# The softmax exponentials of three attention layers, kept in PSUM beside SBUF

## The edit

ScalarE now writes each chunk's exponentials twice: first into a new PSUM tile `exps`, from which VectorE's multiply (L1006) and rescaling (L1014) take their factor, and then the 4 rounds' exponentials into `wv` in SBUF, as before, where TensorE (and, in `att`, ScalarE's own multiplies) read them. The second write has a semaphore of its own, `exp_kept`, for which TensorE and ScalarE wait.

```diff
+        exps = m.ps("exps", [P, SLOTS, 512])
+        exps_of = lambda k: exps[:, k, 0:(ROUNDS + 1) * h].rearrange("p (r h) -> p r h", h=h)
...
                     dve.tensor_tensor(w[:, 0:dve_rounds, :, 0:dh], row[:, 0:dve_rounds, v0:v0 + D].rearrange("p r (h d) -> p r h d", d=dh),
-                                      w[:, 0:dve_rounds, :, dh:dh + 1].to_broadcast([P, dve_rounds, h, dh]), ALU.mult).then_inc(weighted, 1)
+                                      exps_of(k)[:, 0:dve_rounds, :].unsqueeze(3).to_broadcast([P, dve_rounds, h, dh]), ALU.mult).then_inc(weighted, 1)
...
-                    dve.tensor_tensor(a, a, wv[:, k, ROUNDS, :, dh:dh + 1].to_broadcast([P, h, av]), ALU.mult).then_inc(rescaled, 1)
+                    dve.tensor_tensor(a, a, exps_of(k)[:, ROUNDS, :].unsqueeze(2).to_broadcast([P, h, av]), ALU.mult).then_inc(rescaled, 1)
...
-                        act.activation(wv[:, k, :, :, dh], score[:, k, :, :], ACT.Exp).then_inc(exped, 1)
+                        act.activation(exps_of(k), score[:, k, :, :], ACT.Exp).then_inc(exped, 1)
+                        act.activation(wv[:, k, 0:ROUNDS, :, dh], score[:, k, 0:ROUNDS, :], ACT.Exp).then_inc(exp_kept, 1)
                         if act_rounds:
-                            act.wait_ge(exped, n)
+                            act.wait_ge(exp_kept, n)
...
                         pe.wait_ge(weighted, i * SLOTS + (k + 1 + SLOTS))
+                        pe.wait_ge(exp_kept, i * SLOTS + (k + 1))
```

More of the change, by code:

```diff
@@ L872, in attend @@
         (own_in, own_rest, chunk_ready, multiplied, summed, maxed, shifted, exped, weighted, act_weighted, peaked, kept, part_sum,
-         rescaled, added, state_set, normed, scattered, passed, biased, gelued, bias_in, tiles_in, den) = (
+         rescaled, added, state_set, normed, scattered, passed, biased, gelued, bias_in, tiles_in, den, exp_kept) = (
             m.sem(s) for s in ("own_in", "own_rest", "chunk_ready", "multiplied", "summed", "maxed", "shifted",
                                "exped", "weighted", "act_weighted", "peaked", "kept", "part_sum", "rescaled", "added", "state_set",
-                               "normed", "scattered", "passed", "biased", "gelued", "bias_in", "tiles_in", "den"))
+                               "normed", "scattered", "passed", "biased", "gelued", "bias_in", "tiles_in", "den", "exp_kept"))
         def blocks_of(eng):
```

## What the kernel has to compute

```python
# layer 1: 8 heads of 32, scores from queries and keys
s = jnp.einsum('edh,edh->eh', q[rows], k[cols])
m = jax.ops.segment_max(s, rows, num_segments=n)
e = jnp.exp(s - m[rows])
z = jax.ops.segment_sum(e, rows, num_segments=n)
attn = e / z[rows]
out = jax.ops.segment_sum(attn[:, None, :] * v[cols], rows, num_segments=n)
...
# layers 2 and 3: 4 heads of 64, scores from two sums per node
e = jax.nn.leaky_relu(alpha_s[src] + alpha_d[dst], 0.2)
m = jax.lax.stop_gradient(jax.ops.segment_max(e, dst, num_segments=n))
ex = jnp.exp(e - m[dst])
alpha = ex / jax.ops.segment_sum(ex, dst, num_segments=n)[dst]
out = jax.ops.segment_sum(h[src] * alpha[:, :, None], dst, num_segments=n)
```

## The kernel as it stood

| what | `att` (120 chunks) | `gt` (240 chunks, two layers) |
|---|---|---|
| GpSimd's gathers L923: busy, idle before them | 518.9 us, 148.5 us | 1005.0 us, 314.4 us |
| of that idle time, ended by nothing but the issue itself | 146.1 us | 300.1 us |
| VectorE's multiply of the rows L1006, mean | 686 ns | 1218 ns |
| VectorE's rescaling L1014 (all operands in SBUF), mean | 422 ns | 426 ns |
| VectorE's addition L1020 (one operand in PSUM), mean | 417 ns | 425 ns |
| ScalarE's exponential L1080, mean | 273 ns | 238 ns |
| idle time of ScalarE before L1080 | 217.3 us | 1218.6 us |

### One profiled run, no edit

One profiled execution on the slowest core, in us unless ns is written; L12 is line 12 of the kernel. 1 busy time (PEld: TensorE's weight loads), 2 busy tenths in 40 slices (PEclk: granted clock), 3 DMA queues, 4 the chain that ended last, 5 costly groups with the idle time before them and its releaser, 6 DMA issues. The chain is left out here.

```text
span 4381.6 us, 67039 instructions
## 1 busy us (share of the span) xinstructions
PE 2784.9 (64%) x15081; PEld 1949.2 (44%) x15082; DVE 2318.8 (53%) x6666; ACT 1480.1 (34%) x4461; POOL 1859.2 (42%) x1885
## 2 busy tenths in 40 slices
PE   6688868855455555465999533555554555555379
PEld 4642455213333333245999522333333333333367
DVE  8679867954678787243111143444444444445321
ACT  0369235942577777111444210111112011111134
POOL 1010011002777777200222337777774777776200
PEclk9889679978676676555999865777767767776589
DMA  0730065024666676202222124334442433433100
GB/s 10 173 96 0 3 147 122 0 66 150 181 191 194 186 201 184 65 12 69 66 82 74 50 75 94 100 101 100 100 100 61 101 101 101 100 101 84 60 26 17
DMA packets 269066, 410.40 MB, mean 94 GB/s; under 512 B 98505, under 2 KB 192427, under 8 KB 268889
## 3 DMA queue, kind: packets, MB, share of 16 engines
q0 software_dynamic: 98256, 295.59, 25.3%
q1 hardware_dynamic: 169036, 112.57, 10.1%
q10 hardware_dynamic: 1728, 1.72, 0.1%
HBM read 369.71 MB, written 40.02 MB: 94 GB/s over the span
## 5 line engine op out<-in xcount | busy, mean ns | idle before, releaser
L1103 PE MATMUL gt_part<-gt_wv,all_ident 128*128 128x260 f32 x1920 | 740.4, 552 | 643.2 <-DVE gt_wv L1006 643.2
L923 POOL DMA_INDIRECT gt_rows<-h_rows,gt_idx x960 | 1005.0, 1047 | 314.4 <-issue 300.1
L1103 PEld LDWEIGHTS gt_part<-gt_wv,all_ident 128*128 128x128 f32 x1920 | 500.8, 273 | 882.7 <-DVE gt_wv L1006 781.2
L1103 PE MATMUL att_part<-att_wv,all_ident 128*128 128x264 f32 x960 | 389.1, 574 | 338.3 <-ACT att_wv L1085 191.8
L923 POOL DMA_INDIRECT att_rows<-kv_rows,att_idx x480 | 518.9, 1081 | 148.5 <-issue 146.1
L1080 ACT ACTIVATE gt_wv<-gt_score 128x20 f32<-128x20 f32 x240 | 57.1, 238 | 1218.6 <-DVE gt_score L1000 1218.6
L1103 PEld LDWEIGHTS att_part<-att_wv,all_ident 128*128 128x128 f32 x960 | 257.9, 281 | 469.5 <-DVE att_wv L1006 326.9
L1085 ACT ACTIVATE att_wv<-att_rows,att_wv 128x32 f32<-128x32 f32 x1920 | 419.9, 308 | 3.9
L979 DVE TENSOR_TENSOR gt_prod<-gt_rows,gat_own 128x16 f32<-128x16 f32 x240 | 42.1, 175 | 576.3 <-SPq L901 552.9
L1006 DVE TENSOR_TENSOR gt_wv<-gt_rows,gt_wv 128x1024 f32<-128x1024 f32 x240 | 292.3, 1218 | 0.7 <-ACT gt_wv L1080 0.4
L1428 PE MATMUL ex_up<-ex_xe,ex_w 128*128 128x128 f32 x1760 | 208.5, 277 | 12.4 <-DVE ex_xe L1392 12.4
(11 more groups left out here) (462 smaller groups left out, 5337.0 us busy)
## 6 DMA issues: line engine op xcount, KB each, us to landing
ex_w<-in_W SPq DMA_DIRECT2D x16, 1024.0 KB, 7.9
gt_rows<-h_rows,gt_idx POOLq DMA_INDIRECT x960, 2.8
ixbs_parts_bc<-key_parts_s SPq DMA_DIRECT2D x14, 1024.0 KB
ixbs_parts_bc<-key_parts_s SPq DMA_DIRECT2D x28, 512.0 KB, 6.7
ixbd_parts_bc<-key_parts_d SPq DMA_DIRECT2D x14, 1024.0 KB
ixbd_parts_bc<-key_parts_d SPq DMA_DIRECT2D x28, 512.0 KB
att_rows<-kv_rows,att_idx POOLq DMA_INDIRECT x480, 3.8
y_rows<-ex_y POOLq DMA_DIRECT2D x55, 128.0 KB, 2.0
```

The lines of the kernel that those rows point to most:

```text
L923: pool.indirect_dma_start(out=rows[:, k, r, :], out_offset=None, in_=table, in_offset=bass.IndirectOffsetOnAxis(ap=idx[:, k, r:r + 1], axi ...
L1103: last = pe.matmul(part[:, k, 0:h * av], c.ident[:, :], wv[:, k, r, :, :].rearrange("p h f -> p (h f)"), start=(r == 0), stop=(r == ROUNDS ...
```

## A guess before measuring

The prediction took GpSimd's gathers to bound all three layers. From 4383 us it took 98 us in the graph attention layers and 17 us in the first attention layer, giving 4268 us, stated as 4270, range 4242 to 4310.

## Timing with the edit

Run time went down by 2.6%.

The kernel after the change takes 4265.26 us (median of 10 runs), against 4384.07 us for the kernel before (10 runs): a ratio of 0.9735, with a 95% interval of 0.9702 to 0.9768. The profiled execution took 4266.11 us, its span 4264.4 us.

The account below looks back on a forecast made before the run.

Parts of the forecast that it names:

- The first step: All three layers: GpSimd's gathers set the pace, idle before them almost all plain issue, about 0.3 us each.
- The 98 us: Graph attention layers: 960 gathers averaging 1.047 us, 0.10 above the undisturbed 0.945, were to lose all of this excess.
- The step that carried it: Graph attention layers: nearly all of the gathers' 98 us excess was due to the multiply L1006.
- The 17 us: First attention layer: the part of the 65 us excess on 480 gathers that was counted to go.
- the whole sum, 4268 us: Whole kernel: 4383 us less 98 and 17 us of gather time, rounded to a prediction of 4270 us.
- the score product hold a gather in nearly every chunk: First attention layer: L977, as long as the gathers' spacing of 1.25 us, still catches one gather in nearly every chunk.
- this product was the remainder: First attention layer: most of the gathers' 65 us excess belongs to score product L977, which keeps its SBUF operands.
- That VectorE's instructions would not get shorter: Multiply L1006 and rescaling L1014: no shorter with a PSUM factor; L1014 and L1020 take the same 0.42 us.
- That the second exponential costs nothing: ScalarE, both kinds of layer: about 0.25 us more a chunk, inside its idle time, so zero.
- The way to a slower kernel: PSUM factor still holds GpSimd; ScalarE paces the first layer, 33 us more, 4416 us; chance of slower 0.04.

## Review

### Why the prediction was right, and where its terms were off

**The cause.** The gain is GpSimd's. Its 1440 gathers set the pace of the three layers. Before the change 236 gathers of the two graph attention layers began while VectorE was multiplying the rows with both operands in SBUF, and together they took 97.5 us more than undisturbed ones (0.945 us each). After it, 229 gathers begin in that same multiply, now with its factor in PSUM, and lose 0.5 us, which is no more than rounding. With the new tile placed in SBUF and all else of the change kept, the kernel took 4387.4 us, beside 4387.6 us for the kernel before: the memory that the factor comes from is the whole effect, as far as these runs resolve it (0.3%). With the multiply alone taking its factor from PSUM, the gathers of these layers took 910.2 us, against 1005.0 before and 907.4 with the full change; with the rescaling alone changed in this way the kernel took 4383.9 us, no difference that could be measured.

The Trainium skill, "SBUF — State Buffer", section "SBUF: two separate sides", has a rule for this: a VectorE instruction with two SBUF inputs and a GpSimd instruction that reads SBUF lock a shared pair of ports against each other. The gather reads its row numbers from SBUF. The trace agrees for the gather that comes second (1.32 us in place of 0.95 when begun 0.72 us into the multiply), and with a PSUM operand the hold is gone (0.95 us when begun 0.73 us into it).

**The first step, that GpSimd's gathers set the pace of the three layers,** was read from the idle time before them, nearly all of it plain issue. It held: 122.7 us came off the gathers, and 118.8 us off the median time. Between the two numbers lie 4 us: from first to last gather the two graph attention layers gained 93.6 us, where their gathers lost 97.6. These 4 us lie in the stretch between the two layers, in which none of these gathers runs: it took 78.1 us before and 81.9 us after, and 82.2 us with the new tile in SBUF; why is not shown.

**The 98 us that the gathers of the two graph attention layers were to lose** came out at 97.6 us. The step that carried it, that nearly all of their time above 0.945 us each was due to the multiply, had been taken from two timeline rows and the mean. Pairing every gather with the VectorE instruction that was running when it began bears it out: 97.5 us began in the multiply.

**The 17 us counted for the gathers of the first attention layer were too small a term**, and no row had given them: it measured 25.1 us. The multiply and the rescaling held 20.0 us (13.4 and 6.6), and all of that went; another 5 us came from the score product, which holds 40.2 us now and held 45.3, as the gathers now begin at other points in it. Such sums move between kernels that hold alike: with the new tile in SBUF the multiply and the rescaling of this layer held 13.1 us, and its gathers took 509.3 us, beside 518.9 before. So that the whole sum, 4268 us, came within 3 us of the 4265.3 measured is in part luck. The prediction also had the score product hold a gather in nearly every chunk; before the change 67 gathers that began in it took over 1.00 us, in 120 chunks, and 61 after. That this product was the remainder was right: with its factor in PSUM as well, the gathers of this layer averaged 948 ns and the kernel took 4237.0 us.

**That VectorE's instructions would not get shorter** held: 1218 to 1214 ns for the multiply, 426 to 421 ns for the rescaling.

**That the second exponential costs nothing** held, and it was cheaper than the 0.25 us a chunk that had been counted: the two writes together take 405 ns (191 + 214) in the graph attention layers where one took 238, so 0.17 us more, and ScalarE still sits idle for 1105 us before them. With the tile in SBUF, and so with the second write but without the gain, the kernel was no slower than before. The way to a slower kernel, a PSUM factor that holds GpSimd as before while ScalarE becomes the pace of the first layer, did not come true: ScalarE still waits 178 us for scores there.

### What to carry to other kernels

When GpSimd issues the transfers that set the pace, look at the spread of their durations, not only at the mean: long ones beside a constant median (here up to 1957 ns beside 946) say that something holds them, and the VectorE instruction that was running when each began says what. An instruction of VectorE with two operands in SBUF can cost the kernel time through GpSimd even where VectorE itself has time to spare, 97.5 us here; moving one operand to PSUM, at the price of a second write on an engine that was mostly idle, took this cost away and left the instruction as long as it was (1218 to 1214 ns). Then count what is left by the instructions that keep both operands in SBUF: 40.2 us here, for the score product.

### What the runs showed that was not expected

A held gather ends at a fixed distance behind the VectorE instruction that holds it, 0.82 us, whatever its start: before the change a multiply ended at 3205.96 + 1.22 = 3207.18 and the gather at 3206.68 + 1.32 = 3208.00; with the new tile in SBUF the ends of such a pair were 3206.17 and 3206.99 us. The 342 gathers of the kernel before that took over 1.05 us began 0.03 to 1.01 us into such an instruction and ended 0.813 to 0.835 us behind it. Set against the 0.945 us of an undisturbed gather, this gives an estimate: a gather is let go about 0.12 us before the recorded end of what holds it.

VectorE is held too, but for far less. These rows of the timeline before show a score product that began 0.04 us ahead of a gather, and one that began 0.04 us after a gather did:

```profile
1310.37 1.33 DVE L977 TENSOR_TENSOR att_prod<-att_rows,at_own 128x1056 f32<-128x1056 f32 x1 [1.51 <-SPq L901]
1310.41 0.94 POOL L923 DMA_INDIRECT att_rows<-kv_rows,att_idx  x1 [0.30 <-issue]
...
1505.44 0.94 POOL L923 DMA_INDIRECT att_rows<-kv_rows,att_idx  x1 [0.30 <-issue]
1505.48 1.26 DVE L977 TENSOR_TENSOR att_prod<-att_rows,at_own 128x1056 f32<-128x1056 f32 x1 [1.59 <-SPq L901]
```

In the first pair the gather is as short as ever and the product took 1.33 us. In the second neither is longer than usual, though both operands lie in SBUF. In the kernel before, the 23 products that began between 0.04 us ahead of a gather's start and 0.03 us behind it took 1.265 to 1.329 us, and all ended 1.288 to 1.292 us after that start, the gathers taking no more than 0.95 us; the 44 that began between 0.03 and 0.5 us behind it took 1.257 to 1.259 us. So, as an estimate, a gather keeps this product waiting until about 0.03 us after the gather's own start. The Trainium skill, "SBUF — State Buffer", section "SBUF: two separate sides", states for this order a hold that lasts the whole GpSimd instruction. Here the measurement decides: about 0.03 us of the gather's 0.94 us. With the product's factor in PSUM as well, no product took more than 1.256 us.

ScalarE's exponential was shorter into PSUM: 191 ns for 128x20, beside 219 ns into the separate tile when that lay in SBUF. Into the strided column of `wv` it took 238 ns before the change, but 221 ns as the second of two writes, with the multiply alone changed; what makes this difference is not shown.
